# Two routed feed-forward phases: the first expert block's weights loaded before its rows and split beside the last shared block, and the last batch's rows scattered before a copy

## The chip, the cores and the metric
The kernel runs on 1 core of a Trainium2 chip. The metric is the device time of one execution in microseconds (us), median of several runs.

## The reference
All arithmetic is float32; x is 8 batches of 512 tokens with 128 features.

```
x = x + 0.5 * ffn(layernorm(x))
x = x + attention(layernorm(x))        # 16 heads of 8 features, softmax over 512 keys
x = x + 0.5 * ffn(layernorm(x))

def ffn(x):                            # 4096 tokens, D 128, F 512, 8 experts, top 2
    logits = x @ Wg
    top_vals, top_idx = top_k(logits, 2)
    top_w = softmax(top_vals)
    sparse = sum over a token's 2 experts e of top_w * (relu(x @ W1[e] + b1[e]) @ W2[e] + b2[e])
    return sparse + relu(x @ Ws1 + bs1) @ Ws2 + bs2
```

Both feed-forward calls take the same weights.

## The kernel before
The kernel is one program in which every engine has its own list of instructions, and semaphores join them. Its stages, in order: route all tokens of the first feed-forward and compute its shared expert (8 **shared blocks** of 512 tokens, `sh[0]`); the routed experts (23 **expert blocks** of 512 sorted rows, `ex[0]`); attention, in whose rounds the routing of the second feed-forward is spread; two of the eight shared blocks of the second feed-forward (`sh[1]`, `EARLY` = 2); its 23 expert blocks (`ex[1]`); the other six shared blocks, and the output. The places where shared blocks hand over to expert blocks are called **seam 1** (from `sh[0]` to `ex[0]`, at about 105 to 130 us) and **seam 2** (from the first two of `sh[1]` to `ex[1]`, at about 838 to 870 us) here. **Seam 3** is where `ex[1]` ends and the shared blocks go on, at about 1014 to 1025 us.

Rows get to the experts through memory. GpSimd (POOL) scatters each token's normalised row twice into `sorted_rows` with indirect DMAs (`pool_scatter`, L777: 8 of them for a batch). SyncE (SP) writes a block of empty rows behind each expert's rows (8 DMAs, L849), waits for the fills and the scatters (L854 to L856), reads the expert and the place of a block into registers (L819, L820) and loads the block's W1 (L826), rows (L828) and W2 (L830), each raising `loaded` by 16, into one of two sets of buffers. `clear(part)` (L836) writes zeros over the first or second half of `k_st`, 1 MB in each of two DMAs (L841); this buffer is attention's and lies over `xT`, which the shared blocks read, so half 0 is cleared once half of the shared blocks is through its first product, and half 1 once all are.

A float32 operand is split into a rounded high part and the rest, and each product is three matmuls (L306 to L308), high times high, and the two mixed ones. One block goes like this. PE transposes the rows (`turn_x`, L314), ACT makes the high part (`x_hi`, L410), DVE the low part (`x_lo`, L713). DVE splits W1 (`w1` L681, `w1_low` L702). PE computes four chunks of the hidden layer (`hidden`), ACT applies bias and relu (L415) and makes the high part (L421), DVE the low part (`h_low`, L718). PE computes the output of the block before from four chunks (`output`), ACT adds the bias (`y`, L428), and PE transposes the result (`turn_y`, L352). DVE takes it out of PSUM (`rows`: L735 for a shared block, L727 and L729 for an expert block). DVE makes the high part of W2 (`w2`, L708), POOL its low part (L796), and POOL scatters the results of an expert block (`send`, 4 indirect DMAs, L805), three blocks behind. The blocks of each kind are a software pipeline, written as a loop of `body(k, ...)` with the block in hand, its predecessor's output, and its pre-predecessor's transposes in one pass. The pipeline of shared blocks runs out before that of expert blocks starts: `turn_x(0)`, `x_hi(0)`, `w1(0)`, `w1_low(0)` and `x_lo(0)` stand between the two. The gates of the top two experts are worked out by ACT (L390) and DVE (`dve_gates`, L587 to L591) at the seams.

In attention's rounds POOL also scatters the second feed-forward's rows for a batch and then copies them into `xn` (L1234) once their scatters have landed; `kept` counts the copies.

The order of the work is written out by hand: each engine takes its instructions as they stand, and a waiting instruction holds all behind it.

## Time and profile before

| | us |
|---|---|
| median of 3 runs | 1076.37 (1076.23 to 1078.25) |
| profiled execution, its own time | 1074.63 |
| its span, from the first to the last instruction | 1072.9 |
| PE busy | 949.9 (89%) |
| VectorE (DVE) busy | 854.7 (80%) |
| ScalarE (ACT) busy | 694.9 (65%) |
| POOL busy | 460.1 (43%) |
| mean granted clock of TensorE | 0.919 of full |

The profile is of one execution; busy shares are means over all stages. The time that a seam costs is seen only in the order of time: which instruction stands first behind it, and what it waited for.

### The profile page before, as it was taken

To read this page: it belongs to the slowest core of one execution; us is meant where nothing else is said; L and a number is where in the kernel's file an instruction comes from. 1 tells how busy PE (TensorE), PEld (TensorE's weight loads), DVE (VectorE), ACT (ScalarE), POOL (GpSimd) and SP (SyncE) were. 2 spreads that over 40 slices of the span, in tenths; PEclk is the share of its full clock that TensorE was granted. 3 is DMA by queue.
4 is the path that set the end of the run, shared out by engine and by line. 5 is a ranking of instruction groups with operands and counts; after the bars stand their busy time and mean duration, and the time that the engine had idled before them with its cause. 6 is when DMAs were issued, how large, how long until landed. Compare 5 with 4: busy or idle time off the path is not lost. (4 is left out here: it accounts for less than half of the span.)

```text
span 1072.9 us, 19441 instructions
## 1 busy us (share of the span) xinstructions
PE 949.9 (89%) x4944; PEld 625.0 (58%) x4944; DVE 854.7 (80%) x2150; ACT 694.9 (65%) x1232; POOL 460.1 (43%) x457
## 2 busy tenths in 40 slices
PE   5799599999429999999998999999996699999995
PEld 4677477777315445455554545455544577777674
DVE  6786599999338879898986889888853589999768
ACT  0456498888311676766665666666672478888784
POOL 5777158888712002020413214030304528888830
PEclk7689799999755999999999999999996789999998
DMA  7133545454123222131404014131100434544335
GB/s 196 46 124 132 173 143 156 154 158 155 49 67 123 92 67 71 37 115 36 127 27 135 28 49 112 35 115 37 39 2 26 163 111 152 154 158 155 101 106 158
DMA packets 88998, 109.56 MB, mean 102 GB/s; under 512 B 14616, under 2 KB 52632, under 8 KB 88920
## 3 DMA queue, kind: packets, MB, share of 16 engines
q1 hardware_dynamic: 78936, 88.09, 27.2%
q0 software_dynamic: 9984, 20.60, 5.8%
q8 instruction: 28, 0.46, 0.2%
q14 instruction: 50, 0.41, 0.1%
HBM read 62.41 MB, written 41.45 MB: 97 GB/s over the span
## 5 line engine op out<-in xcount | busy, mean ns | idle before, releaser
L1113 DVE TENSOR_REDUCE sb_nmax<-banks 128x1 f32<-128x512 f32 x512 | 330.9, 680 | 39.0 <-PE banks L952 32.8
L1051 ACT ACTIVATE sb_probs<-banks 128x512 f32<-128x512 f32 x320 | 179.3, 605 | 122.3 <-PE banks L961 118.0
L961 PE MATMUL banks<-sb_xb,sb_xT 128*128 128x512 f32 x512 | 229.5, 453 | 2.5 <-ACT sb_probs L1051 2.0
L952 PE MATMUL banks<-sb_xT,sb_xb 128*128 128x512 f32 x512 | 213.4, 427 | 15.5 <-DVE sb_nmax L1113 8.9
L805 POOL DMA_INDIRECT expert_rows<-sb_y_rows,sb_result_i x184 | 196.1, 1066 | 50.5 <-issue 49.7
L718 DVE TENSOR_TENSOR sb_h_lo<-banks,sb_h_hi 128x512 fp32r<-128x512 f32 x248 | 165.4, 685 | 44.6 <-ACT sb_h_hi L421 43.9
L961 PEld LDWEIGHTS banks<-sb_xb,sb_xT 128*128 128x128 f32 x512 | 96.6, 190 | 128.7 <-ACT sb_probs L1051 75.7
L421 ACT ACTIVATE sb_h_hi<-banks 128x512 fp32r<-128x512 f32 x248 | 148.7, 600 | 14.7 <-PE banks L308 3.3
L415 ACT ACTIVATE banks<-banks,sb_b_col 128x512 f32<-128x512 f32 x184 | 122.5, 666 | 26.2 <-PE banks L308 15.7
L952 PEld LDWEIGHTS banks<-sb_xT,sb_xb 128*128 128x128 f32 x512 | 100.7, 197 | 52.0 <-DVE sb_nmax L1113 32.4
L782 POOL DMA_INDIRECT sorted_rows<-sb_y_rows,sb_row_i x64 | 62.4, 976 | 94.1 <-DVE sb_row_i L553 76.8
L973 PE MATMUL banks<-sb_probs,sb_v_st 128*32 128x512 f32 x640 | 101.9, 605 | 0.1
L1051 ACT ACTIVATE sb_w_raw<-banks 128x512 f32<-128x512 f32 x128 | 73.1, 597 | 39.0 <-PE banks L961 37.1
L482 POOL TENSOR_SCALAR sb_vare<-sb_mv 128x4 f32<-128x4 f32 x24 | 6.0, 249 | 209.4 <-DVE sb_mv L475 209.3
L306 PE MATMUL banks<-sb_xb,sb_w_hi 128*128 128x512 f32 x184 | 85.4, 464 | 9.2 <-DVE sb_xb L713 4.6
L796 POOL TENSOR_TENSOR sb_w_lo<-sb_w_raw,sb_w_hi 128x512 fp32r<-128x512 f32 x46 | 59.9, 1303 | 58.4 <-DVE sb_w_hi L708 57.5
L308 PE MATMUL banks<-sb_xb,sb_w_lo 128*128 128x512 f32 x184 | 73.8, 401 | 0.0
L307 PE MATMUL banks<-sb_xb,sb_w_hi 128*128 128x512 f32 x184 | 73.8, 401 | 0.0
L306 PE MATMUL banks<-sb_h_hi,sb_w_hi 128*128 128x512 f32 x184 | 72.5, 394 | 0.0
L308 PE MATMUL banks<-sb_h_hi,sb_w_lo 128*128 128x512 f32 x184 | 72.5, 394 | 0.0
L782 POOL DMA_INDIRECT sorted_rows<-sb_xn,sb_row_i x64 | 62.5, 976 | 22.2 <-issue 17.9
L307 PE MATMUL banks<-sb_h_lo,sb_w_hi 128*128 128x512 f32 x184 | 71.9, 391 | 0.0
(180 smaller groups left out, 1737.3 us busy)
## 6 DMA issues: line engine op xcount, KB each, us to landing
sb_w_raw<-in_L_ffn_W_dram SPq DMA_DIRECT2D x92, 256.0 KB, 3.1
sb_x_rows<-sorted_rows SPq DMA_DIRECT2D x46, 260.0 KB, 3.2
sb_picked<-expert_rows SPq DMA_DIRECT2D x16, 512.0 KB, 4.7
sb_xb<-q_stacks SPq DMA_DIRECT2D x32, 192.0 KB
sb_xT<-k_stacks SPq DMA_DIRECT2D x128, 48.0 KB
sorted_rows<-sb_no_tokens SPq DMA_DIRECT2D x16, 260.0 KB, 2.6
sb_xT<-sb_probs SPq DMA_DIRECT2D x4, 1024.0 KB, 6.4
q_stacks<-sb_qk_hi SPq DMA_DIRECT2D x14, 256.0 KB
```

Of the source, the lines that this page charges most:

```text
L306: pe.matmul(o, wh, xh, start=first, stop=False)
L307: pe.matmul(o, wh, xl, start=False, stop=False)
L308: return pe.matmul(o, wl, xh, start=False, stop=last)
L415: act.activation(bank[:, H_BANK + c, :], bank[:, H_BANK + c, :], ACT.Relu, bias=bias)\
L421: act.activation(h_hi[:, c, :], bank[:, H_BANK + c, :], ACT.Copy).then_inc(s["h_hi"], 1)
L718: dve.tensor_tensor(h_lo[:, c, :], bank[:, H_BANK + c, :], h_hi[:, c, :].bitcast(F32), ALU.subtract)\
L782: pool.indirect_dma_start(xs, bass.IndirectOffsetOnAxis(ap=row_i[:, QT * b + t, j:j + 1], axis=0), rows[:, t, :], None).then_inc(s["scatte ...
L805: pool.indirect_dma_start(ys, bass.IndirectOffsetOnAxis(ap=result_i[:, par, j:j + 1], axis=0), y_rows[:, par, j, 0:D], None).then_inc(s["s ...
L952: pe.matmul(bank[:, S_BANK + third(par, j), :], q_st[:, g, qt * P:(qt + 1) * P], k_st[:, g, r, :], start=True, stop=True).then_inc(at["s_p ...
L961: pe.matmul(bank[:, ST_BANK + third(par, s), :], k_st[:, g, r, kt * P:(kt + 1) * P], q_st[:, g, :], start=True, stop=True).then_inc(at["st ...
L1051: act.activation(ring(s), bank[:, ST_BANK + third(par, s), :], ACT.Exp).then_inc(at["probs"], 1)
L1113: dve.tensor_reduce(nmax[:, g % 2, r:r + 1, qt], bank[:, S_BANK + third(par, j):S_BANK + third(par, j) + 1, :], AX.X, ALU.max, negate=True ...
```

## The change
Block 0 of the experts is treated apart at both seams.

- SP: after the fills it reads block 0's expert and place and loads its W1 and W2 at once, without waiting for the scatters. Then it waits until both have landed (`loaded` at 32) and for fills and scatters, loads the rows, and goes on to block 1. `clear(1)`, which stood ahead of block 0's loads, stands behind block 1's.
- DVE: `w1(0)` is issued behind the second `h_low` of the last shared block, `w1_low(0)` behind the third, and `x_lo(0)` between the last two `rows`. `w1(0)` waits for 32, not 48.
- PE: `turn_x(0)` stands ahead of the last chunk of the last shared block's output, behind the transposes of the block before it. ACT: `x_hi(0)` stands ahead of the last shared block's `y`.
- POOL: in the last two rounds of attention the two copies into `xn` stand behind both scatters, so the scatter of the last batch no longer stands behind the copy of the last but one.
- DVE: `dve_gates` of the second feed-forward moves from seam 2 to seam 3.

```diff
-            if routed:
-                turn_x(0, 0, 0)
...
+                    if c == 2 and then and k == count:
+                        pe.wait_ge(rt[f]["counted"], NSH)
+                        pe_turn_x(pe, then, 0, 0, 0)
...
+                if then and k == count:
+                    act_x_hi(act, then, 0, 0)
                 if exists(k - 1 - lo, count - lo):
                     y(k - 1, 1 - par)
...
+        def dve_w1(dve, s, k, par, half):
+
+            dve.wait_ge(s["loaded"][par], 32 if isinstance(k, int) and k == 0 else 48 * (half + 1))
...
+                        if c == 1 and then and k == count - 1:
+                            dve_w1(dve, then, 0, 0, 0)
+                        if c == 2 and then and k == count - 1:
+                            dve_w1_low(dve, then, 0, 0)
...
                 if exists(k - 2 - lo, count - lo):
                     rows(k - 2, par, half - 1)
+                if then and k == count:
+                    dve_x_lo(dve, then, 0, 0)
...
-            if s is ex[0]:
-                clear(1)
+
             sp.wait_ge(rt[f]["blk"], 1)
+            e, rows_k = source(0)
+            weights_1(e, 0)
+            weights_2(e, 0)
+            sp.wait_ge(s["loaded"][0], 32)
             sp.wait_ge(rt[f]["filled"], 16 * E)
             for p in range(2):
                 sp.wait_ge(rt[f]["scattered"][p], 16 * 2 * NT // 2)
-            steps(sp, 0, count, 2, 2 + (count - 2) // 2 * 2, body)
+            rows_of(rows_k, 0)
+            body(1, 1, 0)
+            if s is ex[0]:
+                clear(1)
+            steps(sp, 2, count, 2, 2 + (count - 2) // 2 * 2, body)
...
                 if 0 <= t - 2:
                     pool_scatter(pool, 1, t - 2, xr[:, t % 2, :, :])
-                    pool.wait_ge(rt[1]["scattered"][t % 2], 16 * 2 * QT * (t // 2))
-                    pool.tensor_copy(xn[:, QT * (t - 2):QT * (t - 1), :], xr[:, t % 2, :, :]).then_inc(kept, 1)
+                for b in range(t - 2, t - 1) if t < ROUNDS - 2 else range(t - 3, t - 1) if t == ROUNDS - 1 else ():
+                    if b >= 0:
+                        pool.wait_ge(rt[1]["scattered"][b % 2], 16 * 2 * QT * (b // 2 + 1))
+                        pool.tensor_copy(xn[:, QT * b:QT * (b + 1), :], xr[:, b % 2, :, :]).then_inc(kept, 1)
...
-            dve_blocks(dve, sh[1], EARLY, False, dve_turned_again(dve, 0))
-            dve_gates(dve, rt[1])
+            dve_blocks(dve, sh[1], EARLY, False, dve_turned_again(dve, 0), then=ex[1])
             dve.wait_ge(kept, NSH + 1)
             dve_blocks(dve, ex[1], NEX, True)
+            dve_gates(dve, rt[1])
```

PE at seam 1, before: the transposes of shared block 6 (`sb_yT`), the last chunk of block 7's output (`ws` are the shared weights), block 7's transposes, and then the first expert block's rows (`sb_x_rows`) and its first product.

```order
L352 MATMUL banks<-sb_ident,sb_yT 128x128 [waits rows_shared0,yT_shared0]
L352 MATMUL banks<-sb_ident,sb_yT 128x128 x3
L306 MATMUL banks<-sb_h_hi,sb_ws_hi 128x512 [waits h_lo_shared0]
L307 MATMUL banks<-sb_h_lo,sb_ws_hi 128x512
L308 MATMUL banks<-sb_h_hi,sb_ws_lo 128x512
L352 MATMUL banks<-sb_ident,sb_yT 128x128 [waits rows_shared0,yT_shared0]
L352 MATMUL banks<-sb_ident,sb_yT 128x128 x3
L314 MATMUL banks<-sb_ident_r,sb_x_rows 128x128 [waits loaded_expert0_0,counted_route0]
L314 MATMUL banks<-sb_ident_r,sb_x_rows 128x128 x3
L306 MATMUL banks<-sb_xb,sb_w_hi 128x512 [waits x_lo_expert0,w1_lo_expert0]
```

The same place of the change (L353 is `turn_y`, L309 `turn_x`, L314 to L316 the product):

```order
L353 MATMUL banks<-sb_ident,sb_yT 128x128 [waits rows_shared0,yT_shared0]
L353 MATMUL banks<-sb_ident,sb_yT 128x128 x3
L309 MATMUL banks<-sb_ident_r,sb_x_rows 128x128 [waits loaded_expert0_0,counted_route0]
L309 MATMUL banks<-sb_ident_r,sb_x_rows 128x128 x3
L314 MATMUL banks<-sb_h_hi,sb_ws_hi 128x512 [waits h_lo_shared0]
L315 MATMUL banks<-sb_h_lo,sb_ws_hi 128x512
L316 MATMUL banks<-sb_h_hi,sb_ws_lo 128x512
L353 MATMUL banks<-sb_ident,sb_yT 128x128 [waits rows_shared0,yT_shared0]
L353 MATMUL banks<-sb_ident,sb_yT 128x128 x3
L314 MATMUL banks<-sb_xb,sb_w_hi 128x512 [waits x_lo_expert0,w1_lo_expert0]
```

The wait for the rows moved ahead of three matmuls of output and four transposes of shared block 7.

SP at seam 1, before: the last fill, `clear(1)` (`sb_xT`), block 0's registers and its three loads.

```order
L849 DMA sorted_rows<-sb_no_tokens 128x520
L841 DMA sb_xT<-sb_probs 128x4x512 [waits h_ps_shared0]
L841 DMA sb_xT<-sb_probs 128x4x512
L819 TENSOR_LOAD sb_blk_e [waits scattered_0_0,scattered_0_1,filled_route0,blk_route0]
L819 ISA x2
L820 TENSOR_LOAD sb_blk_at
L820 ISA x2
L826 ISA
L826 DMA sb_w_raw<-in_L_ffn_W_dram 128x512
L828 ISA
L828 DMA sb_x_rows<-sorted_rows 128x4x130
L830 DMA sb_w_raw<-in_L_ffn_W_dram 128x512
```

The same place of the change, up to the row load of block 0 (L835):

```order
L866 DMA sorted_rows<-sb_no_tokens 128x520
L826 TENSOR_LOAD sb_blk_e [waits blk_route0]
L826 ISA x2
L827 TENSOR_LOAD sb_blk_at
L827 ISA x2
L831 ISA
L831 DMA sb_w_raw<-in_L_ffn_W_dram 128x512
L839 DMA sb_w_raw<-in_L_ffn_W_dram 128x512
L835 ISA [waits scattered_0_0,scattered_0_1,filled_route0,loaded_expert0_0]
L835 DMA sb_x_rows<-sorted_rows 128x4x130
```

The two clears left this place (they stand behind block 1's three loads), both weight loads moved ahead of the wait for the scatters, and the row load now waits for the weights as well.

DVE at seam 1 in the change, from the second `h_low` of shared block 7 on (two of them stand in the first row); before, all four `h_low` and three `rows` (`sb_X`) stood together, and then the gates, `w1`, `w1_low` and `x_lo`.

```order
L722 TENSOR_TENSOR sb_h_lo<-banks,sb_h_hi 128x512 [waits h_hi_shared0] x2
L684 CAST sb_w_hi<-sb_w_raw 128x512 [waits loaded_expert0_0]
L722 TENSOR_TENSOR sb_h_lo<-banks,sb_h_hi 128x512 [waits h_hi_shared0]
L705 TENSOR_TENSOR sb_w_lo<-sb_w_raw,sb_w_hi 128x512 [waits w1_hi_expert0]
L722 TENSOR_TENSOR sb_h_lo<-banks,sb_h_hi 128x512 [waits h_hi_shared0]
L739 SCALAR_TENSOR_TENSOR sb_X<-banks,sb_X 128x512 [waits rows_ps_shared0] x2
L710 TENSOR_TENSOR sb_xb<-banks,sb_xb 128x512 [waits x_hi_expert0]
L739 SCALAR_TENSOR_TENSOR sb_X<-banks,sb_X 128x512 [waits rows_ps_shared0]
```

A wait for a load now stands ahead of the last two `h_low` of the shared block, and `x_lo` ahead of its last `rows`.

## Rows read from the trace of the kernel before

**Rows 1.** SP's own waits, 90 to 125 us: engine line, for whom, total, times, longest.

```profile
SPq L856 <- DMA sorted_rows<-sb_xn,sb_row_i: 6.3, 1, 6.3
```

**Rows 2.** Timeline of SP, seam 1: start, length, instruction, tile, count.

```profile
95.28 8.74 SPq L849 DMA_DIRECT2D sorted_rows<-sb_no_tokens  x8
106.29 1.70 SPq L841 DMA_DIRECT2D sb_xT<-sb_probs  x2
...
116.87 0.45 SPq L830 DMA_DIRECT2D sb_w_raw<-in_L_ffn_W_dram  x1
118.67 0.33 SPq L826 DMA_DIRECT2D sb_w_raw<-in_L_ffn_W_dram  x1
...
124.95 0.33 SPq L826 DMA_DIRECT2D sb_w_raw<-in_L_ffn_W_dram  x1
```

**Rows 3.** Timeline of POOL, seam 1: the last scatter.

```profile
107.67 0.95 POOL L782 DMA_INDIRECT sorted_rows<-sb_xn,sb_row_i  x1 [0.30 <-issue]
```

**Rows 4.** Windows, seam 1: length, five engines' busy time, granted clock, DMA share, GB/s.

```profile
112.00:113.00 1.00, 0.00 (x0) 0.00 (x0) 0.97 (x3) 0.00 (x0) 0.00 (x0) 1.00 1.05 391
...
114.00:115.00 1.00, 0.00 (x0) 0.00 (x0) 0.00 (x0) 0.00 (x0) 0.00 (x0) 0.62 0.01 4
```

**Rows 5.** The line L828, all 46 row loads: from issue to landing.

```profile
DMA to landing us min/median/max: 3.0/3.2/3.5
```

**Rows 6.** Timeline of PE, seam 1: in brackets the idle time before, and its releaser.

```profile
120.43 0.72 PE L314 MATMUL banks<-sb_ident_r,sb_x_rows 128*128 128x128 f32 x4 [8.56 <-DMA sb_w_raw<-in_L_ffn_W_dram]
122.87 0.76 PE L306 MATMUL banks<-sb_xb,sb_w_hi 128*128 128x512 f32 x1 [1.72 <-DVE sb_xb L713]
...
131.73 0.45 PE L314 MATMUL banks<-sb_ident_r,sb_x_rows 128*128 128x128 f32 x4
```

**Rows 7.** Timeline of DVE, seam 1: second low part of shared block 7, first of expert block 0.

```profile
104.71 0.69 DVE L718 TENSOR_TENSOR sb_h_lo<-banks,sb_h_hi 128x512 fp32r<-128x512 f32 x1 [0.49 <-ACT sb_h_hi L421]
...
125.96 0.69 DVE L718 TENSOR_TENSOR sb_h_lo<-banks,sb_h_hi 128x512 fp32r<-128x512 f32 x1 [2.77 <-ACT sb_h_hi L421]
```

**Rows 8.** Waits of POOL, 144 to 276 us, the expert blocks from block 3 on.

```profile
POOL sb_w_lo L796 <- DVE sb_w_hi L708: 5.6, 1, 5.6
```

**Rows 9.** Timeline of SP, seam 2.

```profile
837.74 8.20 SPq L849 DMA_DIRECT2D sorted_rows<-sb_no_tokens  x8
...
862.56 0.33 SPq L826 DMA_DIRECT2D sb_w_raw<-in_L_ffn_W_dram  x1
```

**Rows 10.** Timeline of POOL, seam 2: the copy of batch 6, the last scatter of batch 7.

```profile
839.18 0.61 POOL L1234 COPY sb_xn<-sb_y_rows 128x520 f32<-128x520 f32 x1 [1.49 <-DMA sorted_rows<-sb_y_rows,sb_row_i]
...
848.82 0.95 POOL L782 DMA_INDIRECT sorted_rows<-sb_y_rows,sb_row_i  x1 [0.30 <-issue]
```

**Rows 11.** Timeline of PE, seam 2: transposes of shared blocks 0 and 1, then expert products.

```profile
853.78 0.66 PE L352 MATMUL banks<-sb_ident,sb_yT 128*128 128x128 f32 x4
...
855.91 0.66 PE L352 MATMUL banks<-sb_ident,sb_yT 128*128 128x128 f32 x4 [0.78 <-ACT sb_yT L428]
...
860.48 0.76 PE L306 MATMUL banks<-sb_xb,sb_w_hi 128*128 128x512 f32 x1 [2.90 <-DVE sb_xb L713]
861.04 0.63 PE L307 MATMUL banks<-sb_xb,sb_w_hi 128*128 128x512 f32 x1
```

**Rows 12.** The page, costliest groups: busy, mean ns of one, idle before it.

```profile
L308 PE MATMUL banks<-sb_xb,sb_w_lo 128*128 128x512 f32 x184 | 73.8, 401 | 0.0
```

**Rows 13.** Timeline of DVE, seam 2: first of three gate operations, `w1(0)`, block 0's first `h_low`.

```profile
857.22 0.17 DVE L587 TENSOR_SCALAR sb_gate<-sb_gap 128x32 f32<-128x32 f32 x1
...
858.04 0.61 DVE L681 CAST sb_w_hi<-sb_w_raw 128x512 fp32r<-128x512 f32 x1
...
863.57 0.69 DVE L718 TENSOR_TENSOR sb_h_lo<-banks,sb_h_hi 128x512 fp32r<-128x512 f32 x1 [2.76 <-ACT sb_h_hi L421]
```

**Rows 14.** Timelines of DVE and of PE, seam 3.

```profile
1023.51 0.68 DVE L655 TENSOR_TENSOR sb_xT<-banks,sb_xT 128x512 fp32r<-128x512 f32 x1
...
1024.34 0.63 PE L241 MATMUL banks<-sb_ident,sb_xn 128*128 128x128 f32 x4 [0.23 <-DVE sb_xT L655]
```

More of the change, by code:

```diff
@@ L302, in pe_turned, with pe_turn_x, pe_blocks @@
             return beside
-        def pe_blocks(pe, s, count, routed, beside=None, lo=0, after=None):
+        def pe_turn_x(pe, s, k, par, half):
+            pe.wait_ge(s["loaded"][par], 48 * (half + 1))
+            wait(pe, s["x_lo"], k)
+            for j in range(SUB):
+                mm = pe.transpose(bank[:, T_BANK, j * P:(j + 1) * P].bitcast(F32R), x_rows_sb[:, par, j, 0:D], ident_r[:, :])
+            mm.then_inc(s["x_ps"], 1)
+        def pe_blocks(pe, s, count, routed, beside=None, lo=0, after=None, then=None, f=0):
             def product(o, wh, wl, xh, xl, first, last):
@@ L705, in w2, with dve_blocks @@
+        def dve_blocks(dve, s, count, routed, beside=None, lo=0, then=None):
             def w2(k, par, half):
```

119 lines of the change are left out of this document (56 added, 63 removed).

## The prediction
> **What bounds the kernel now.** I read the views in the order in which they narrow the question. The busy shares put PE first (89%), but say nothing of a seam, so I went to the waits of 90 to 125 us. SP stood 6.3 us for the scatters of the first feed-forward, by far its last wait [rows 1]. The timelines show what hangs on it: POOL had issued its last scatter by 108.62 [rows 3], `clear(1)` had gone out at 106.29 [rows 2], the DMA engines were full until about 114, and only then did the wait end [rows 4]. At seam 2, with no clears about, a scatter's landing ended POOL's wait 1.49 us after the scatter before it [rows 10]. So at seam 1 some 4.3 us of the wait are the clears' doing. Block 0's last load went out at 116.87 and PE transposed at 120.43 after 8.56 us of idleness [rows 2, 6], 3.56 us from issue. PE's first expert product came 2.44 us later, and DVE's first low part 3.09 us after that, at half clock [rows 6, 7].
>
> What follows decides whether time won at a seam is kept. In 132 us from block 3 on, POOL waited for another engine once only, at the start [rows 8]: it runs back to back, so the expert phase goes at POOL's pace from there, and a block 3 that is ready x us earlier ends the phase x us earlier. Blocks 0 to 2 go at DVE's pace. I therefore measure each seam by DVE's first low part of block 0: 125.96 and 863.57 [rows 7, 13].
>
> **Seam 1, part by part.** Without clears the last scatter should land 1.4 to 1.5 us after 108.62, at 110.1; the row load goes out 0.1 later and lands 3.0 to 3.5 after that [rows 5], so `turn_x(0)` can start at 113.35. The weights leave SP earlier: fills end at 104.02, reading a block's registers costs 1.35 (117.32 to 118.67) [rows 2], so W1 goes at 105.4 and W2 at 105.9, landing at 109.0 with the row load's 3.0 to 3.5 taken for it. That is just before the scatters, so the added wait of SP for `loaded` costs nothing here.
>
> The same landing is a new wait on DVE. `w1(0)` stands behind the low part that began at 104.71 [rows 7], so DVE stands from 105.4 to 109.0, and behind it are two low parts, `w1_low` and the `rows` of shared block 5. Adding up DVE's durations (0.6, 0.6, 1.0, 0.65, 0.65, as the traces of these lines give them less overlap) the `rows` end at 112.6, and PE's transposes of block 6, which wait for them, end at 113.2. That meets the rows at 113.35: the stall fits, with next to nothing to spare.
>
> Then PE works off what was put behind `turn_x`: 0.4 for the transposes, then what at seam 2 lies between two `turn_y` (853.78 to 855.91, less 0.4 for the first: 1.7, the product and ACT's `y`) [rows 11], then 0.45. At full clock the expert product starts at 115.9. PE will have stood nearly still since block 7's second output chunk, and before, the granted clock fell in the second from 114 on (0.62), with PE idle behind the shared blocks [rows 4]. I take half clock, 1.2 GHz, here: a matmul 0.63 instead of 0.40 [rows 11, 12] adds 0.7 over these, so 116.65. `x_lo` is done by 115.5 and not in the way. DVE's low part follows 3.09 later, at 119.75, against 125.96: **6.2 us won**.
>
> A cap stands close by. Block 2's loads wait for POOL's low part of W2(0), whose high part DVE makes only behind `rows(7)` and the gates. They went at 124.95, the last of them 1 us later, to land some 3.5 after that (129.5), and PE wanted them at 131.73 [rows 2, 6]: 2.2 us of slack. By the same adding up they go at 120.55 now, 4.4 earlier, so the shift can't exceed 6.6.
>
> **Seam 2.** Fills end at 845.94 [rows 9], W1 goes at 847.3, W2 at 847.8, landing at 850.9. The scatters come earlier: the copy of batch 6 is out of the way (0.61, and 1.49 of waiting, less the 0.3 that lies between scatters anyway), so the last one ends at 847.8 instead of 849.77 [rows 10] and lands at 849.2. Now the weights land last, and of 1.8 us won on POOL nothing arrives: the row load goes at 851.05 for the weights' sake, 2 us ahead of before, and lands at 854.2. DVE reaches `w1(0)` at 851.5 and doesn't wait. PE's transposes of block 0 start at 853.78 as before, `turn_x` at 854.2, and the transposes of block 1 move from 855.91 to 856.25, the expert product to 856.7 instead of 860.48: 3.8 us. PE has been busy up to here, so its clock should hold, which gives back three matmuls' worth between the product's start and DVE (0.23 us each: 0.7). **4.5 us won.** The cap, by seam 1's 6.8 from the load of block 2 to PE: that load went at 862.56 [rows 9], comes 2.7 earlier, and with 2.2 of slack allows 4.9.
>
> **Seam 3.** The gates' three operations took 0.82 (857.22 to 858.04) [rows 13], which the above has already taken from seam 2. They now stand before `xT_lo` at 1023.51, for which PE waited at 1024.34 [rows 14], and the chain that ended last runs through both. **0.8 us lost.** The bounds are 0 and 0.8.
>
> **The rest** is nothing: the clears' 2 MB are written at 113.5 to 121 instead, and `k_st` is first used in attention, 170 us later; the copies have until the end of attention's last round and DVE asks for them behind the low parts, at 855 or later.
>
> The sum is 6.2 + 4.5 - 0.8 = 9.9 us. The profiled execution took 1074.63, so it would take 1064.7; the median of the runs is 1.74 above it, and I forecast **1066.5 us**.
>
> **A rule that speaks against the change.** Both the clears and block 2's loads are issued by SP, and the loads now come after the clears. The clears kept the DMA engines busy from 108 to 113.7, 5.7 us [rows 4]; issued at 113.45 behind block 1's loads, they would be done at about 121.2, and block 2's, issued from 120.55, wait 0.3 us at most. The Trainium skill, DMA: Bandwidth & Descriptors, section "Queues, rings and completion order", says that on each DMA engine the descriptors of one issuing engine's ring are consumed in order, and that rings of different issuers take turns packet by packet. By it block 2's loads stand behind all of the clears, and the scatters of before only shared with them. The sum by rows alone has the 0.3 us within its cap; by the rule it would be the same, or a little worse if the clears take longer.
>
> **The rivals.**
> - *The weights or the clears cost a little more (0.13).* The two joints at seam 1 have 0.1 and 0.4 us to spare. For it speaks that the fills' and the scatters' traffic is in flight when the weights go; against it that 46 row loads landed within 0.5 us of each other [rows 5]. A landing 2.5 us late takes 2.5: 1069.0 us.
> - *The scatters are not faster without the clears (0.08).* Then they land at 114.35 as before, and the rows at 117.6: 4.3 us of seam 1's gain are gone, 1070.8 us. What speaks against it is seam 2's 1.49.
> - *More than forecast (0.10).* Both caps are reached and the gates lie beside other work at seam 3: 6.6 + 4.9 = 11.5, 1064.9 us. For it: PE's clock may hold at seam 1 too.
> - *Slower (0.02).* The one mechanism that could do it is the order on SP's queue at seam 1: block 2's loads stand behind the clears, and each us that they land after 125.5 is a us of the whole. The change is slower than before once they land over 9.9 us late, and over 12.1 us late it is so by more than 0.2%: the clears would have to take some 18 us where they took 5.7 [rows 4]. Beside block 1's loads alone I see nothing that would stretch them so; the time would be 1079 us.
> - The forecast itself has the rest, 0.67, with its own range of 1064.8 to 1068.5.
>
> **How the numbers follow.** The low end is the cap's 1064.9 less 0.9 for the median's own spread (1076.23 to 1078.25); the high end takes in the late landing and most of the slow scatters, 1070.3. Less than 2 in 10 is left outside, the slower rival and part of the slow scatters among it. 0.2% is 2.2 us, about what a measurement of this kernel can tell from no change. All but the slower rival end faster; I keep 0.04 for several misses that add up to no change: 0.94 faster, 0.04 within 0.2%, 0.02 slower.
>
> **What the profile after would show.** SP's wait for the scatters shrinks from 6.3 to near 1 us at seam 1, `turn_x` starts near 113.4 and near 854.2 minus seam 1's gain; DVE has a new wait of 3.6 us for the weights with `w1(0)` at 109.0; PE's idle time before `turn_x` is split in two by shared block 7's third output chunk; the first low part of block 0 is 6.2 earlier. At seam 2, all less 6.2, no wait on DVE, PE's product behind `turn_y(1)` at full clock, and at seam 3 the gates between `rows` and `xT_lo`. The prediction is wrong if the scatters land late without the clears, if the weights land after 110, if PE's clock behaves otherwise, or if POOL is not back to back from block 3 on.

## The result: a gain of 4 to 5 us where 10 were forecast

The changed kernel took 1071.45 us, the median of 6 runs (1069.62 to 1073.04), against 1076.07 of before (1072.02 to 1078.25) in the same comparison: ratio 0.9961, 95% interval 0.9942 to 0.9979. In a second comparison it was 1070.59 against 1076.5, ratio 0.9954 (0.9939 to 0.9969). So it is faster by 4 to 5 us, outside the forecast range of 1064.0 to 1070.3. The traced execution took 1070.43 of its own, span 1068.7.

Line numbers have moved: L309 is `turn_x`, L314 to L316 a product, L684 and L705 the high and low part of W1, L717 the high part of W2, L722 `h_low`, L739 a shared block's rows, L789 the scatter, L803 POOL's low part of W2, L831 and L839 the weights' loads, L835 the row load, L858 the clears, L876 SP's wait for the scatters.

SP at seam 1, the timeline of the changed kernel (answers to [rows 2]):

```profile
102.44 0.37 SPq L831 DMA_DIRECT2D sb_w_raw<-in_L_ffn_W_dram  x1
102.91 0.37 SPq L839 DMA_DIRECT2D sb_w_raw<-in_L_ffn_W_dram  x1
111.57 0.39 SPq L835 DMA_DIRECT2D sb_x_rows<-sorted_rows  x1
...
114.84 1.32 SPq L858 DMA_DIRECT2D sb_xT<-sb_probs  x2
122.47 0.34 SPq L831 DMA_DIRECT2D sb_w_raw<-in_L_ffn_W_dram  x1
```

Its POOL, the last three scatters (answers to [rows 3]); the second column is the duration:

```profile
106.24 1.24 POOL L789 DMA_INDIRECT sorted_rows<-sb_xn,sb_row_i  x1 [0.30 <-issue]
107.79 0.95 POOL L789 DMA_INDIRECT sorted_rows<-sb_xn,sb_row_i  x1 [0.30 <-issue]
109.05 0.96 POOL L789 DMA_INDIRECT sorted_rows<-sb_xn,sb_row_i  x1 [0.30 <-issue]
```

Its DVE and then its PE over the same stretch (answer to [rows 7] and [rows 6]):

```profile
106.75 0.62 DVE L684 CAST sb_w_hi<-sb_w_raw 128x512 fp32r<-128x512 f32 x1 [4.76 <-DMA sb_w_raw<-in_L_ffn_W_dram]
...
107.87 1.05 DVE L705 TENSOR_TENSOR sb_w_lo<-sb_w_raw,sb_w_hi 128x512 fp32r<-128x512 f32 x1
...
121.32 0.69 DVE L722 TENSOR_TENSOR sb_h_lo<-banks,sb_h_hi 128x512 fp32r<-128x512 f32 x1 [0.61 <-ACT sb_h_hi L423]
```

```profile
108.02 0.50 PE L314 MATMUL banks<-sb_h_hi,sb_ws_hi 128*128 128x512 f32 x1 [3.10 <-DVE sb_h_lo L722]
...
114.55 0.72 PE L309 MATMUL banks<-sb_ident_r,sb_x_rows 128*128 128x128 f32 x4 [3.19 <-DMA sb_x_rows<-sorted_rows]
...
117.45 1.12 PE L353 MATMUL banks<-sb_ident,sb_yT 128*128 128x128 f32 x4 [0.78 <-ACT sb_yT L430]
118.22 0.78 PE L314 MATMUL banks<-sb_xb,sb_w_hi 128*128 128x512 f32 x1
```

The pattern is the one forecast: the row load leaves 1.56 us behind the last scatter's end (110.01), `turn_x` follows 2.98 later, the product 3.67 after that at half clock, the low part 3.10 after the product. DVE's first low part stands at 121.32 where it stood at 125.96, 4.6 us earlier and not 6.2. Two things are already odd: the last scatter ends 1.39 us later than before, in code that ran ahead of every edit but the weights' loads and DVE's work on them, and one scatter took 1.24 us.

Seam 2 in the changed kernel: SP, POOL, PE, DVE (answers to [rows 9 to 13]):

```profile
845.61 0.35 SPq L831 DMA_DIRECT2D sb_w_raw<-in_L_ffn_W_dram  x1
846.07 0.38 SPq L839 DMA_DIRECT2D sb_w_raw<-in_L_ffn_W_dram  x1
849.45 0.39 SPq L835 DMA_DIRECT2D sb_x_rows<-sorted_rows  x1
```

```profile
844.34 0.96 POOL L789 DMA_INDIRECT sorted_rows<-sb_y_rows,sb_row_i  x1 [0.30 <-issue]
845.30 0.63 POOL L1261 COPY sb_xn<-sb_y_rows 128x520 f32<-128x520 f32 x1
848.13 0.62 POOL L1261 COPY sb_xn<-sb_y_rows 128x520 f32<-128x520 f32 x1 [2.20 <-DMA sorted_rows<-sb_y_rows,sb_row_i]
```

```profile
854.36 0.66 PE L353 MATMUL banks<-sb_ident,sb_yT 128*128 128x128 f32 x4 [0.78 <-ACT sb_yT L430]
860.02 0.63 PE L314 MATMUL banks<-sb_xb,sb_w_hi 128*128 128x512 f32 x1 [1.87 <-DVE sb_w_lo L705]
```

```profile
857.18 0.69 DVE L722 TENSOR_TENSOR sb_h_lo<-banks,sb_h_hi 128x512 fp32r<-128x512 f32 x1 [0.96 <-ACT sb_h_hi L423]
```

Only one scatter's landing is waited for now. PE keeps full clock up to 860. It stands 1.87 us of that time waiting for block 1's W1, and the matmuls that follow take 0.63 us: half clock (1.2 GHz). The windows show it; the number after POOL is the granted clock:

```profile
858.00:860.00 2.00, 0.15 (x1) 0.00 (x0) 2.00 (x4) 1.97 (x5) 0.00 (x0) 1.00 0.50 107
860.00:862.00 2.00, 1.98 (x5) 1.59 (x6) 1.97 (x6) 1.39 (x3) 0.00 (x0) 0.56 0.86 279
```

Seam 3 is as forecast, the gates between the rows and `xT_lo` (answer to [rows 14]):

```profile
1018.58 0.17 DVE L590 TENSOR_SCALAR sb_gate<-sb_gap 128x32 f32<-128x32 f32 x1
...
1019.40 0.69 DVE L658 TENSOR_TENSOR sb_xT<-banks,sb_xT 128x512 fp32r<-128x512 f32 x1
```

### The profile page after: what moved, and what is told of

It reads as the page before. It is cut to its first block and busy times, and to the rows that moved or that the text cites. A ratio compares the mean times of both kernels' runs of the same rounds, so it can differ in the third digit from the quotient of the medians.

```text
span 1068.7 us, 19439 instructions
## 1 busy us (share of the span) xinstructions
PE 947.0 (89%) x4944; PEld 622.2 (58%) x4944; DVE 855.4 (80%) x2150; ACT 696.3 (65%) x1232; POOL 460.3 (43%) x457
## 2 busy tenths in 40 slices
DMA packets 88998, 109.56 MB, mean 103 GB/s; under 512 B 14616, under 2 KB 52632, under 8 KB 88920
## 5 line engine op out<-in xcount | busy, mean ns | idle before, releaser
L722 DVE TENSOR_TENSOR sb_h_lo<-banks,sb_h_hi 128x512 fp32r<-128x512 f32 x248 | 165.4, 686 | 34.1 <-ACT sb_h_hi L423 33.3
L789 POOL DMA_INDIRECT sorted_rows<-sb_y_rows,sb_row_i x64 | 62.4, 975 | 93.9 <-DVE sb_row_i L556 76.5
L314 PE MATMUL banks<-sb_xb,sb_w_hi 128*128 128x512 f32 x184 | 84.5, 459 | 6.3 <-DVE sb_w_lo L705 3.9
L803 POOL TENSOR_TENSOR sb_w_lo<-sb_w_raw,sb_w_hi 128x512 fp32r<-128x512 f32 x46 | 59.9, 1303 | 51.3 <-DVE sb_w_hi L717 50.5
L316 PE MATMUL banks<-sb_xb,sb_w_lo 128*128 128x512 f32 x184 | 73.4, 399 | 0.0
L314 PE MATMUL banks<-sb_h_hi,sb_w_hi 128*128 128x512 f32 x184 | 72.9, 396 | 0.0
L789 POOL DMA_INDIRECT sorted_rows<-sb_xn,sb_row_i x64 | 62.8, 981 | 23.2 <-issue 17.9
L316 PE MATMUL banks<-sb_h_hi,sb_w_lo 128*128 128x512 f32 x184 | 72.7, 395 | 0.0
```

Of the source, the lines that this page charges most:

```text
L314: pe.matmul(o, wh, xh, start=first, stop=False)
L316: return pe.matmul(o, wl, xh, start=False, stop=last)
L722: dve.tensor_tensor(h_lo[:, c, :], bank[:, H_BANK + c, :], h_hi[:, c, :].bitcast(F32), ALU.subtract)\
L789: pool.indirect_dma_start(xs, bass.IndirectOffsetOnAxis(ap=row_i[:, QT * b + t, j:j + 1], axis=0), rows[:, t, :], None).then_inc(s["scatte ...
```

## The experiments

Ratios are to the kernel before, with 95% intervals. "Seam 1 as in the change" and so on means that the rest of the kernel is that of before.

**1. Only seam 1.** `pe_blocks(pe, sh[0], ..., then=ex[0])` and its fellows stay, seam 2 is undone:

```
-            pe_blocks(pe, sh[1], EARLY, False, pe_turned(pe, 0), then=ex[1], f=1)
+            pe_blocks(pe, sh[1], EARLY, False, pe_turned(pe, 0))
```

> Only seam 1 as in the change (weights ahead of the rows, preparation among the last shared block, clear(1) behind block 1's loads); seam 2, the copies and the gates as before. Theory A (the gains at the seams are real, two of them are partly given back on the spot, the rest of what is missing is scatter between executions): the first low part of block 0 comes 11.3 us after the end of the last scatter, where it came 17.3 us after it, and about 0.9 us of that is lost again where block 3's loads land; the ratio to before is 1 - 5.1/1076 = 0.9953. Theory B (the change makes attention about 1.4 us longer, and the start about 1.0 us, in every execution): 0.9975, and the stretch from the last store of the first expert phase to the last scatter of the second is 1.4 us longer than the 556.1 us before.

Measured 0.9965 (0.9952 to 0.9978): 3.8 us, between the two theories. Counted from the last scatter the low part comes after 11.39 us, as theory A has it. But the stretch from the last store to the last scatter was 558.8 us, 2.8 longer than in the trace of before and longer than theory B's 1.4; the traces of before and of the change that follow have 553.4 to 556.8, so this one stays unexplained.

**2. Only seam 2**, with the copies' order and the gates; seam 1 is undone:

```
-            dve_blocks(dve, sh[0], NSH, False, dve_route(dve), then=ex[0])
+            dve_blocks(dve, sh[0], NSH, False, dve_route(dve))
```

> Only seam 2 as in the change (weights ahead of the rows, preparation among the last shared block, the last batch sent ahead of a copy, the gates behind the expert phase); seam 1 and clear(1) as before. Theory A: block 0's first low part comes 3.9 us earlier counted from the same point, then TensorE waits for w1_lo of block 1, its granted clock falls to half for that block and gives 1.4 us back; with 0.8 us for the gates the whole gains 1.7 us, ratio 0.9984. Theory C (the fall of the clock was an accident of that one execution): no fall, and 3.2 us, 0.9970.

0.9985 (0.9975 to 0.9995): 1.6 us, which leaves theory C's 3.2 outside. The clock did not fall for block 1 in this trace, so theory A's reason is not the one here, though its size came out.

**3. Only `clear(1)` behind block 1's loads**, everything else as before:

```
-            if s is ex[0]:
-                clear(1)
             sp.wait_ge(rt[f]["blk"], 1)
...
             body(1, 1, 0)
+            if s is ex[0]:
+                clear(1)
```

> The kernel before with one edit: clear(1) goes out behind block 1's loads. If the clears alone made the last scatters land late, SP's wait for the scatters falls from 6.3 us to about 2, block 0's loads go out 4.3 us earlier, and so does all behind them; less what block 3's loads take back (0.9), the ratio is about 0.9968. If the scatters land as late without the clears, it is 1.000. Were it the move of the clears that earns nearly all of the change, it would be 0.996 like the change itself.

0.9974 (0.9961 to 0.9987): 2.8 us. Moving two DMA issues earns more than half of the whole change. The row load left at 113.65, 3.34 behind the last scatter's end (110.31), with the registers and W1's load between them; in the trace of before it left 7.76 behind it.

**4. The changed kernel again**, timed:

> The changed kernel once more. Theory A: the median is again within 0.2% of 1071.5, and this execution loses less than the last at the start (the first scatter ended 1.0 us later than before) or in attention (1.4 us longer than before), since both are scatter. Theory B: both losses are there again, with the same sizes.

0.9954 (0.9939 to 0.9969). The median, 1070.59, is theory A's. Block 3 did not wait and the clock held at seam 2, but the losses that theory B names were there again: the start was late (last scatter's end 110.95), and attention took 1.1 us longer than in the trace of before. Neither theory had it right as a whole, so I traced both kernels more often.

**5. Before, three times, and after, a third time.**

> The kernel before, traced once more. Theory D: the traced execution of before was early. In every other trace its last scatter of the first feed-forward ends 1.1 to 2.3 us later than 108.62, and in the one with the clears where they were (only seam 2 changed) block 0's row load went out only 0.5 us later for a scatter 1.6 us later, since the clears end that wait and not the scatter. So here too the last scatter ends at about 110.2 and the row load goes out at 116.9 (+0.5), block 0's first low part at 126.6: the true gain of seam 1 is about 5 us against 6.0 counted from the last scatter. Theory A: the row load follows the last scatter by the same 7.8 us as before, at 118.

> A third trace of the kernel before, for the same numbers. Theory D: last scatter about 110.2, row load 116.9; theory A: row load 7.8 us after the last scatter. Attention, from the last store of the first expert phase to the first scatter of the second feed-forward, took 347.3 us in before and 348.1 to 350.0 in four of the five kernels since: if that is scatter, these traces of before show 347.3 to 349 too; if the change made it, they show 347.3.

> A fourth trace of the kernel before, for the same numbers as the third: last scatter about 110.2, row load about 116.9, attention's stretch between 347.3 and 349 us.

> A third trace of the changed kernel. Its clock at seam 2 fell to half for block 1 in the first trace and held in the second: if a fall is the rule, it falls here and block 1 gives back 1.4 us; if it is the exception, blocks 0 to 3 are all 3.4 us early there, counted from the second feed-forward's first scatter. Block 3 of the first expert phase waited 0.7 us for its load in the first trace only; I expect none here. Counted from the last scatter, seam 1's first low part comes 11.3 to 11.5 us after it.

The row loads of before left at 116.69, 113.33 and 117.60, and its own times were 1074.3, 1070.26 and 1073.67: the execution on which I forecast is one of several. With a fifth (1075.96, experiment 10) they differ by up to 5.7 us, and their row loads by 4.3. Theory D is half right (the scatter's lateness doesn't carry over), but its constant 116.9 isn't one. Attention's stretch, 346.9 to 347.2 us in these three, runs from 346.4 to 348.8 in the four traces of the change: the 1.1 us are within that scatter. In the changed kernel's third trace the clock fell to half for block 1 of seam 2 again, block 3 did not wait, and the low part came 11.26 us behind the last scatter, as expected. SP of the second of these traces, beside [rows 2]:

```profile
101.72 1.70 SPq L841 DMA_DIRECT2D sb_xT<-sb_probs  x2
...
113.33 0.39 SPq L828 DMA_DIRECT2D sb_x_rows<-sorted_rows  x1
```

`clear(1)` left at 101.72 instead of 106.29. It waits for shared block 7's last hidden product, and that started at 101.30 instead of 105.86. Why so much earlier? The windows from 60 to 90 us, first of before as forecast on, then of this trace:

```profile
60.00:70.00 10.00, 9.36 (x43) 7.18 (x42) 8.92 (x43) 5.58 (x10) 7.85 (x10) 0.83 0.14 47
70.00:80.00 10.00, 9.16 (x55) 7.50 (x54) 6.87 (x31) 5.24 (x10) 7.88 (x10) 0.83 0.73 252
80.00:90.00 10.00, 9.16 (x56) 7.44 (x55) 7.38 (x34) 5.30 (x9) 7.56 (x9) 0.84 0.16 54
```

```profile
60.00:70.00 10.00, 9.33 (x62) 7.22 (x60) 9.29 (x46) 6.56 (x11) 7.85 (x10) 1.00 0.14 47
70.00:80.00 10.00, 8.69 (x59) 6.90 (x58) 7.61 (x33) 6.64 (x13) 7.86 (x10) 1.00 0.74 253
80.00:90.00 10.00, 9.23 (x62) 7.70 (x63) 7.83 (x38) 6.16 (x11) 7.56 (x9) 1.00 0.17 55
```

The granted clock, a mean of stretches at 1.2 and at 2.4 GHz, was 0.83 there and 1.00 here, in the same instructions. These 30 us are not all of it: of five other traces with 0.83 there, three have the product at 105.0 to 105.2, two at 108.5 and 110.0. Over the whole first 100 us the mean clock orders all 18 traces: 0.86 with a product at 101.3, 0.85 at 102.5 to 103.0, 0.81 at 105.0 to 105.2, 0.80 at 105.7 to 106.3, 0.78 at 107.2 and 108.5, 0.76 at 110.0. The last scatter ends within 108.6 to 111.0. All traces of either order of seam 1 (us):

| trace | shared 7's last hidden product | last scatter ends | row load | product of block 0 |
|---|---|---|---|---|
| before, forecast on | 105.86 | 108.62 | 116.38 | 122.87 |
| before, 2nd to 4th | 105.68 / 101.30 / 107.17 | 110.34 / 108.57 / 109.91 | 116.69 / 113.33 / 117.60 | 123.33 / 120.20 / 124.30 |
| before, 5th (experiment 10) | 106.04 | 110.36 | 117.09 | 123.63 |
| only seam 2 changed | 105.84 | 110.21 | 116.87 | 123.85 |
| changed, 1st to 3rd | 102.45 / 102.81 / 102.95 | 110.01 / 110.95 / 110.95 | 111.57 / 112.64 / 112.52 | 118.22 / 119.33 / 119.11 |
| changed, 4th (experiment 11) | 103.00 | 110.19 | 111.89 | 118.27 |
| only seam 1 changed | 104.95 | 109.71 | 111.49 | 118.00 |
| W1 of block 1 early (experiment 7) | 105.07 | 109.38 | 110.95 | 117.50 |
| row load freed (experiment 9) | 108.47 | 108.91 | 110.76 | 120.62 |

Before, the row load comes 10.4 to 12.0 us behind the hidden product, and 4.8 to 7.8 behind the scatter. After, it comes 1.6 to 1.9 behind the scatter in all seven traces, with the product anywhere from 102.5 to 108.5; the last of them is of experiment 9, where the row load doesn't wait for the weights, and experiment 8 shows what late shared blocks do where it does. The mean product is at 123.0 before (6 traces) and 118.7 after (7): 4.3 us, not 6.2.

**6. Seam 1 in another order.** The stretched scatters were the other open point. The third trace of the changed kernel has two, POOL and then DVE:

```profile
106.75 1.41 POOL L789 DMA_INDIRECT sorted_rows<-sb_xn,sb_row_i  x1 [0.30 <-issue]
108.46 1.23 POOL L789 DMA_INDIRECT sorted_rows<-sb_xn,sb_row_i  x1 [0.30 <-issue]
109.99 0.96 POOL L789 DMA_INDIRECT sorted_rows<-sb_xn,sb_row_i  x1 [0.30 <-issue]
```

```profile
106.70 0.61 DVE L684 CAST sb_w_hi<-sb_w_raw 128x512 fp32r<-128x512 f32 x1 [4.22 <-DMA sb_w_raw<-in_L_ffn_W_dram]
...
107.83 1.07 DVE L705 TENSOR_TENSOR sb_w_lo<-sb_w_raw,sb_w_hi 128x512 fp32r<-128x512 f32 x1
```

Each began while DVE was at W1. The edit, for seam 1 alone: PE turns x behind the last `turn_y`, ACT copies it behind the last `y`, and on DVE

```
+                if then is ex[0] and k == count + 1:
+                    for p in range(2):
+                        dve.wait_ge(rt[0]["scattered"][p], 16 * 2 * NT // 2)
+                    dve_w1(dve, then, 0, 0, 0)
+                    dve_w1_low(dve, then, 0, 0)
```

> The changed kernel with seam 1 in another order: VectorE makes W1's high and low part of block 0 behind the last shared block's rows, and only once all scatters have landed; TensorE turns block 0's rows behind the last turn_y instead of ahead of shared block 7's last output chunk, ScalarE copies them behind the last y. Theory P (a scatter that GpSimd writes out stands still while VectorE works on W1, both operands in SBUF: in all four traces with that work among the scatters one or two of the last three took 1.23 to 1.80 us, never in the other six): all scatters take 0.96 us again and the last ends 0.3 to 0.8 us earlier. Theory Q (the stretch comes from the weights' loads on the DMA engines): the scatters are as long as in the changed kernel, as the loads stay where they are. By both, the product comes 1.8 us after turn_x(0) instead of 3.7, and VectorE doesn't stand for the weights. Together by P about 2.5 us off the changed kernel, ratio to before 0.993; by Q 1.9 us, 0.9937.

0.9918 (0.9896 to 0.9941), 1067.63 us. The weights' loads are where they were in SP's order, and left at 106.57 and 107.05, among the last scatters. Every one of these took 0.95 to 0.96 us: theory P. Its PE:

```profile
111.66 0.66 PE L353 MATMUL banks<-sb_ident,sb_yT 128*128 128x128 f32 x4 [0.78 <-ACT sb_yT L430]
113.96 0.51 PE L309 MATMUL banks<-sb_ident_r,sb_x_rows 128*128 128x128 f32 x4 [1.64 <-DMA sb_x_rows<-sorted_rows]
115.97 0.76 PE L314 MATMUL banks<-sb_xb,sb_w_hi 128*128 128x512 f32 x1 [1.50 <-DVE sb_xb L712]
```

The product comes 2.01 us behind `turn_x`, not 3.67: the shared block's last chunk and its `turn_y` are over before the rows arrive. The edit moves both DVE's work on W1 and `turn_x`, so it doesn't part what each of them is worth in time.

**7. W1 of block 1 earlier.** `dve_w1` and `dve_w1_low` of block 1 stand ahead of block 0's first `h_low`:

```
+                        if c == 0 and early:
+                            dve_w1(dve, s, 1, 1, 0)
+                            dve_w1_low(dve, s, 1, 1)
                         h_low(k, c)
```

> The changed kernel with W1 of block 1 prepared (high and low part) ahead of the first low part of block 0, at both seams. At seam 2 TensorE waited 1.87 us for w1_lo of block 1 and in two of four traces its granted clock then fell to half for block 1, which cost 1.4 us. Theory H (the wait brings the fall): the wait shrinks to about 0.9 us, the clock holds, and block 3 on comes 1.0 to 2.4 us earlier counted from the second feed-forward's last scatter; ratio to before 0.9935 to 0.9945. Rival: block 2 is held by its own load (it leaves when block 0's W2 is prepared, which doesn't move), and at most 0.5 us arrives, 0.995.

0.9932 (0.9910 to 0.9954) in a comparison whose before ran at 1075.21; against the change's 0.9954 the intervals overlap. The trace shows that the wait did not shrink, 1.92 us instead of 1.87, and that the clock fell for block 1 all the same. The reason (POOL, then DVE):

```profile
856.84 1.62 POOL L809 TENSOR_TENSOR sb_w_lo<-sb_w_raw,sb_w_hi 128x512 fp32r<-128x512 f32 x1 [8.04 <-DVE sb_w_hi L717]
```

```profile
856.66 0.64 DVE L684 CAST sb_w_hi<-sb_w_raw 128x512 fp32r<-128x512 f32 x1
857.33 1.98 DVE L705 TENSOR_TENSOR sb_w_lo<-sb_w_raw,sb_w_hi 128x512 fp32r<-128x512 f32 x1
```

DVE's low part of W1 took 1.98 us instead of 1.06, POOL's of W2 1.62 instead of 1.29, as they overlapped. POOL's began inside DVE's cast, and DVE's low part then ended 0.85 us behind POOL's end (859.31 behind 858.46). The edit was eaten by its own collision.

**8. Both edits:**

> Both edits together. If they add up, 3 to 4 us off the changed kernel, ratio to before 0.992; if seam 1's block 2 is held by its load, which the first edit brings forward with everything else, still 0.993. Both would be the fastest version here.

0.9924 (0.9901 to 0.9947), no better than experiment 6. Here the shared blocks were latest of all (109.97), the weights left at 110.19, and the row load waited for them until 113.71.

**9. The row load freed of the weights.** Block 0's two weights signal a semaphore of their own, and SP's wait for them is gone:

```
-            weights_1(e, 0)
-            weights_2(e, 0)
-            sp.wait_ge(s["loaded"][0], 32)
+            weights_1(e, 0, s["ahead"])
+            weights_2(e, 0, s["ahead"])
```

> The changed kernel, but block 0's row load no longer waits for block 0's weights (they are counted by themselves). The prediction said that at seam 2 the weights land last and hold the row load. If that is what holds block 0, the row load there leaves 1.5 us behind the last scatter instead of 4.1, and the first low part comes up to 2.5 us earlier. What I expect by the trace instead: the product of block 0 waits for the second shared block's turn_y, so the row load leaves 2.5 us earlier and the first low part at most 0.3 us earlier; ratio to the kernel before 0.9954 as for the changed kernel.

0.9934 (0.9910 to 0.9957), where 0.9954 was expected; the intervals overlap. At seam 2 the row load left 3.20 us behind the last scatter (4.15 in the changed kernel's first trace), not 1.5, and the low part came 11.64 behind it. The three traces with the freed load (experiments 12 and 13 too) have 11.3 to 11.7 there, six without it 11.8 to 12.4 (leaving out experiments 7 and 8, where block 1's W1 stands ahead of that low part), so it is worth about 0.5 us: PE's product waits for the shared block's `turn_y` anyway. At seam 1 the trace is a case of late shared blocks (clock 0.83 from 60 to 90): W2 left at 109.56, and

```profile
112.58 0.61 DVE L688 CAST sb_w_hi<-sb_w_raw 128x512 fp32r<-128x512 f32 x1 [4.58 <-DMA sb_w_raw<-in_L_ffn_W_dram]
```

which put the product at 120.62, 2 us later than elsewhere though the rows were requested earliest of all.

**10 and 11. One more trace of each kernel**, for the relation found above:

> One more trace of the kernel before. Theory E (before the change the row load hangs on the last shared block, not on the scatters): row load 10.4 to 12.0 us behind the last hidden product's start of shared block 7, whatever the end of the last scatter. Rival: a fixed 7.8 us behind the last scatter.

> One more trace of the changed kernel. Theory E: row load 1.6 to 1.8 us behind the last scatter if W2 left before 107.5, else 3.1 us behind W2's issue; a scatter that VectorE's work on W1 overlaps takes 1.2 to 1.8 us, and none is stretched if that work begins after the last one.

Before: last hidden product 106.04, row load 117.09, 11.05 apart, 6.73 behind the scatter; theory E holds. After: row load 1.70 behind the scatter. No scatter was stretched although both of DVE's operations overlapped one: these scatters began 0.12 us ahead of the cast and at about the start of the low part (107.97 against 107.95), so overlap alone does not do it, and my rule was too simple.

**12 and 13. Experiment 6 with the row load freed, and that with block 1's W1 around the first `h_low`:**

```
+                            dve_w1(dve, s, 1, 1, 0)
                         h_low(k, c)
+                            dve_w1_low(dve, s, 1, 1)
+                            dve_x_lo(dve, s, 1, 1)
```

> The faster order of seam 1 (weights prepared behind the last shared block, once the scatters have landed) and the row load freed of the weights' landing at both seams. Where the shared blocks are late, as in the trace of the version with both edits, the row load waited for the weights (113.71 for a last scatter at 110.38); here it leaves 1.6 to 1.9 us behind the last scatter in every execution. If that matters, the ratio to before is 0.990 to 0.992; if the late shared blocks themselves hold block 0, it is 0.992 as without it.

> As g1, and for block 1 W1's high part is made ahead of block 0's first low part and its low part right behind it, ahead of x's low part. GpSimd is then done with its low part of block 0's W2, so the collision that took VectorE's low part from 1.06 to 1.98 us should not be there. TensorE's wait ahead of block 1's product at seam 2 falls from 1.87 to 1.3 us; 0.6 us per seam at most, ratio lower than g1's by 0.0005 to 0.001, and 1.4 us more in executions in which the clock then holds.

0.9919 (0.9901 to 0.9938) and 0.9916 (0.9898 to 0.9934): 1066.41 and 1066.54 us, like experiment 6 within what can be told. The shared blocks were not late in the traced execution of experiment 12 (product at 105.86), so whether the freed load helps where they are stays open. In the last one PE's wait fell to 1.39 us and DVE's low part took 1.07 again, as expected; the gain over experiment 12 that was to come of it can't be told from none. These three are the fastest versions, by their medians 3 to 4 us ahead of the change.

## Why the prediction missed

Means of the five traces of before and the four of the change, stretch by stretch (us, lowest and highest in brackets). The own times of these executions differ by 4.7 (1073.8 and 1069.1), as the stretches do:

| stretch | before | changed | difference | forecast |
|---|---|---|---|---|
| start to seam 1's first low part of block 0 | 126.0 (123.3 to 127.4) | 121.8 (121.3 to 122.4) | -4.1 | -6.2 |
| to the last store of the phase | 167.9 | 168.0 | +0.1 | 0 |
| to the first scatter of the second feed-forward's third batch | 347.3 (346.9 to 348.0) | 347.5 (346.4 to 348.8) | +0.2 | 0 |
| to the second feed-forward's last scatter's end | 207.6 (206.6 to 208.8) | 207.0 (206.7 to 207.4) | -0.6 | -2.0 |
| to seam 2's first low part of block 0 | 14.0 (13.7 to 14.3) | 12.1 (11.8 to 12.4) | -1.9 | -2.5 |
| to POOL's low part of block 3 | 18.0 (18.0 to 18.1) | 18.8 (18.0 to 19.5) | +0.8 | 0 |
| to the last store | 150.0 | 150.1 | 0 | 0 |
| to the last instruction | 41.2 | 42.0 | +0.8 | +0.8 |

The terms of the sum that failed are these: seam 1 earned 4.1 us for 6.2, the copies' order 0.6 for 2.0, block 0 at seam 2 1.9 for 2.5, and "the rest is nothing" was a loss of 0.8 behind it. In turn:

**Seam 1, what bounded it before: wrong.** "At seam 1 some 4.3 us of the wait are the clears' doing" took one execution's wait for a constant. The clears hang on the shared blocks, and these on PE's clock, so the row load left 4.8 to 7.8 us behind the last scatter's end, 6.7 on average, and the trace of [rows 2, 3] was at the upper end. With the clears out of the way it was 3.34 (experiment 3); by that the clears' doing was 1.4 to 4.4 us, not always 4.3. The change replaces a time that follows the shared blocks by one that follows the scatters; what that earns is a mean over executions, 4 us. Against the changed kernel's mean of 118.7 it was 1.5 in the best execution of before (120.20) and 5.6 in the worst (124.30).

**Seam 1, where the 2.1 us went.** From the last scatter's end to the low part the forecast had 17.3 us before (125.96 less 108.62) and 11.1 after; the means are 16.4 and 11.3. That is 1.1 us less. The other 1.0 is that the last scatter itself ended later in the changed kernel, at 110.5 on average against 109.6. The forecast counted from 108.62 in both; two of the five executions of before had it there, three 1.3 to 1.7 us later. Some 0.5 of it is the stretching told below; the rest may be scatter.

**Seam 1, what bounds it after: right in each duration** (1.56, 2.98, 3.10 us, half clock, the weights' landing 3.8 us behind W2's issue where 3.1 were taken). The weights landed ahead of the scatters, and DVE stood 4.76 us for 3.6 forecast. What the prediction did not weigh is `turn_x`'s place on PE. PE stood 3.19 us for the rows at 114.55, while DVE's last low part for the shared block had been there since 109.53, so the chunk and the `turn_y` behind `turn_x` could have been over by then. In experiment 6 they were, and the product came 1.7 us sooner behind `turn_x`.

**Blocks 1 to 3 of the first phase: right on average.** The phase took 168.0 us for 167.9. PE waited 0.7 us for block 3's load in the first trace of the change and block 3 came 0.9 later for it; the second trace of before lost 1.0 at the same place, three of the four of the change nothing to speak of. It stands in three of the eleven traces with a new seam 1 and in two of the six with the old, so it is scatter as far as can be told.

**The scatters beside DVE's work: not in the prediction, and visible in the trace of before.** In four of the six traces with W1 prepared among the scatters, in the change's order and with an overlap, the last scatters took 0.28 to 0.84 us longer in all. Of the five stretched ones four began 0.05 to 0.63 us into one of DVE's two operations, and each of these ended about 0.8 us behind that operation (108.16 behind 107.31, 109.69 behind 108.90 in the trace above); the fifth had the cast begin 0.51 us into it, and stays unexplained. The kernel before has the same in most of its expert blocks. POOL and DVE at 199 to 203 us:

```profile
199.55 1.21 POOL L805 DMA_INDIRECT expert_rows<-sb_y_rows,sb_result_i  x1 [0.17 <-issue]
201.07 1.19 POOL L805 DMA_INDIRECT expert_rows<-sb_y_rows,sb_result_i  x1 [0.30 <-issue]
202.56 0.95 POOL L805 DMA_INDIRECT expert_rows<-sb_y_rows,sb_result_i  x1 [0.30 <-issue]
```

```profile
198.69 1.20 DVE L681 CAST sb_w_hi<-sb_w_raw 128x512 fp32r<-128x512 f32 x1
200.42 1.04 DVE L702 TENSOR_TENSOR sb_w_lo<-sb_w_raw,sb_w_hi 128x512 fp32r<-128x512 f32 x1
```

The first two scatters of a block begin inside the cast and inside the low part, and end 0.87 and 0.80 us behind them. In that trace 76 of the 184 scatters of results begin so and take 1.18 to 1.23 us, the other 108 take 0.95 to 1.01. By such rows the stretching at seam 1 could have been forecast.

The Trainium skill, SBUF — State Buffer, section "SBUF: two separate sides", says that VectorE and GpSimd share one pair of ports as an exclusive lock, which goes to whichever starts first and is held for the whole instruction; that VectorE takes it for a float32 copy from SBUF to SBUF, and for two inputs in SBUF against a GpSimd operation that reads SBUF; and that GpSimd cannot write the descriptors of its DMA meanwhile. The traces agree with a lock: 0.96 us again where DVE's work was moved off (experiment 6), and DVE's low part 1.98 instead of 1.06 where it met POOL's (experiment 7). The scatter at 107.97, which took 0.96 us though the low part had begun at 107.95, and the fifth stretched one are not accounted for by it.

**Seam 2, the copies' order: mechanism right, size diluted.** Like for like it earns what was said: 208.7 to 208.9 with the old order in four traces, 206.7 to 207.4 with the new in nine. (The prediction's parts add up to 1.8; its 847.8 takes 2.0.) But in the other three traces with the old order PE's clock held at full through the last routing of attention, where it otherwise fell, and these had 206.6 to 207.1; the windows at 818 of before and of its second trace:

```profile
818.00:820.00 2.00, 1.13 (x6) 0.76 (x5) 0.00 (x0) 0.69 (x1) 0.00 (x0) 0.50 0.00 0
```

```profile
818.00:820.00 2.00, 1.13 (x9) 0.92 (x10) 0.55 (x4) 0.69 (x1) 0.00 (x0) 1.00 0.00 0
```

With the new order it held there in one of eleven (205.2) and fell some 4 us later than usual in another (205.6). Whether the order has a part in that, or it is chance, stays open.

**Seam 2, block 0: 1.9 instead of 2.5.** The weights landed last, as forecast (3.4 us behind W2's issue), but so did the scatters: the last one took 2.8 us from its end to its landing (845.30 to 848.13) where [rows 10] has 1.5 for one without the weights beside it. Experiment 9 shows that the weights hold block 0 by about 0.5 us; `turn_y` holds it for the rest.

**Seam 2, block 1: "rest is nothing" was wrong.** DVE makes W1 of block 1 only behind block 0's first low part, so with block 0 earlier and at full clock PE stands 1.87 us in front of block 1. The clock fell after it in five of the eleven traces with the new seam 2, and those blocks took 1.1 to 1.5 us longer. Before, the cold stretch lay on block 0 [rows 11]; it can move rather than go.

**Seam 3, and back to back from block 3 on: right** to 0.1 us.

**The clears ahead of block 2's loads: harmless in the changed kernel, as forecast.** PE's `turn_x` of block 2 never waited there; in the first trace the loads left at 122.47, when the clears' traffic was ending (DMA share 1.04 from 121 to 122 us, 0.46 in the next). But where block 0 came earlier still, the clears did hold them. In experiment 6 block 2's loads left from 119.50 on, issuing its row load took 1.07 us where it takes 0.39, the DMA engines were full until past 124, and PE waited:

```profile
125.44 0.53 PE L309 MATMUL banks<-sb_ident_r,sb_x_rows 128*128 128x128 f32 x4 [0.46 <-DMA sb_w_raw<-in_L_ffn_W_dram]
```

```profile
123.00:124.00 1.00, 1.00 (x6) 0.83 (x5) 0.97 (x5) 0.92 (x2) 0.00 (x0) 1.00 1.09 334
125.00:126.00 1.00, 0.56 (x5) 0.56 (x6) 1.00 (x2) 0.28 (x1) 0.80 (x1) 1.00 0.00 0
```

PE stood so for 0.69 us in experiment 8 and 0.84 in experiment 13, and for 0.07 in experiment 12. At 125.44 block 2 is 6.3 us earlier than in [rows 6], so the prediction's cap of 6.6 is about right. What is ahead of these loads on the DMA engines is mostly the clears' 2 MB; no run moves them further back.

**The rivals.** The first (weights a little late) happens where the shared blocks are late (experiments 8 and 9); the second (slow scatters) in a small form and for a reason I had not named. They were priced at 1069.0 and 1070.8 us, both below the 1071.45 that was measured: it took misses at both seams together. The chances put 0.67 on a forecast whose base was one trace.

## What to carry to other kernels

Ask of a wait not only how long it is but what it follows, and trace the kernel before several times: a stretch that hangs on a clock moved by 5.9 us between executions of the kernel before (101.30 to 107.17), more than the change was worth. When an edit moves work on VectorE with both ends in SBUF, look at what GpSimd issues or computes beside it; how long its scatters take beside such an operation may stand in the trace of before already. And prepare the next phase behind the last work of the old one when its data come late: the order that fills a stall can hold back what the stall was waiting for.

## What the hardware showed that I had not expected

- The same instructions got a granted clock of 0.83 or 1.00 over 30 us (60 to 90), from one execution to the next, with PE busy 87% to 94% in both. Over the first 100 us of 18 traces the mean clock ran from 0.76 to 0.86, and the shared blocks ended up to 8.7 us apart, the later the lower it was.
- A 128-row scatter that GpSimd writes out takes 0.96 us, and 1.2 to 1.8 us when it begins inside VectorE's 0.61 us cast or 1.07 us subtraction in SBUF; begun 0.07 to 0.12 us ahead of it, 0.95 to 0.96 us in all four cases. In the expert blocks of the kernel before, 1.18 to 1.23 us in all 76 cases that begin inside one of the two.
- A scatter landed 1.4 to 1.6 us behind its end on GpSimd at seam 2 before, and 1.9 to 3.2 us in the eleven traces with the new seam 2, where 0.5 MB of weights are loaded beside it and POOL's copy follows at once; no run parts the two.
